# Token sums and first norms spread one to an LSTM step; the last three batches' sums and output norms moved to VectorE

**Trace summary.** How to read it: one execution, slowest core, us unless ns; L and a number is a source line. 1 busy time by engine, 2 the same in 40 slices (tenths; PEclk the granted TensorE clock), 3 DMA queues, 4 the chain that set the end, 5 groups by cost and what they waited for, 6 DMA issues and landing times. The chain is left out here.

```text
span 571.2 us, 12634 instructions
## 1 busy us (share of the span) xinstructions
PE 539.4 (94%) x3711; PEld 438.7 (77%) x3711; DVE 448.1 (78%) x1271; ACT 438.6 (77%) x1089; POOL 323.5 (57%) x376
## 2 busy tenths in 40 slices
PE   7799998988999999999999999899999999999983
PEld 6799997655777789888877777777877877777761
DVE  1467775788777877777765788799999999999982
ACT  2477775888666676675856655699999999999992
POOL 2355552466534442423322567658888888888646
PEclk8899999999999999999999999999999999999998
DMA  7900000000000000000000000001111111111101
GB/s 199 290 5 1 1 2 1 1 1 1 0 1 0 1 2 1 1 0 1 0 2 0 1 9 11 29 21 38 48 46 38 37 55 37 37 46 46 49 20 37
DMA packets 18727, 15.91 MB, mean 28 GB/s; under 512 B 1248, under 2 KB 16000, under 8 KB 18688
## 3 DMA queue, kind: packets, MB, share of 16 engines
q1 hardware_dynamic: 18048, 15.14, 9.0%
q10 hardware_dynamic: 640, 0.28, 0.2%
HBM read 7.03 MB, written 4.19 MB: 20 GB/s over the span
## 5 line engine op out<-in xcount | busy, mean ns | idle before, releaser
L1026 ACT ACTIVATE prob<-prob,neg_max 128x256 f32<-128x256 f32 x256 | 140.6, 585 | 0.1
L500 ACT ACTIVATE gate<-bank,bias_half 128x512 f32<-128x512 f32 (+2 forms) x164 | 107.6, 674 | 11.0 <-DVE hid L621 8.3
L386 POOL TENSOR_TENSOR ax_lo<-hid,ax_hi 128x512 fp32r<-128x512 f32 (+2 forms) x32 | 48.1, 1503 | 87.5 <-DVE ax_hi L625 87.5
L666 PE MATMUL bank<-h_hi,w_hi 128*128 128x512 f32 (+2 forms) x230 | 92.6, 402 | 5.3 <-ACT gate L500 4.4
L1077 DVE CUSTOM_DVE_ANT_0 prob<-bank,masked 128x256 f32<-128x256 f32 x256 | 91.5, 414 | 3.3 <-PE bank L1156 3.3
L668 PE MATMUL bank<-h_hi,w_lo 128*128 128x512 f32 (+2 forms) x230 | 90.9, 395 | 0.0
L667 PE MATMUL bank<-h_lo,w_hi 128*128 128x512 f32 (+2 forms) x230 | 90.8, 395 | 0.0
L386 POOL TENSOR_TENSOR h_lo<-hid,h_hi 128x512 fp32r<-128x512 f32 (+2 forms) x34 | 53.9, 1585 | 58.8 <-DVE h_hi L625 58.8
L621 DVE SCALAR_TENSOR_TENSOR hid<-gate,h1b 128x512 f32<-128x512 f32 (+2 forms) x66 | 54.7, 828 | 41.3 <-ACT h1b L507 20.8
L507 ACT ACTIVATE h1b<-cell 128x512 f32<-128x512 f32 (+2 forms) x66 | 39.8, 616 | 60.4 <-DVE cell L611 47.5
L1026 ACT ACTIVATION_READ_ACCUMULATOR prob<-prob,neg_max 128x1 f32 x256 | 71.0, 278 | 0.0
(11 more groups left out here) (131 smaller groups left out, 1303.9 us busy)
## 6 DMA issues: line engine op xcount, KB each, us to landing
adj_nat<-res SPq DMA_DIRECT2D x32, 128.0 KB, 2.0
out_dram<-result SPq DMA_DIRECT2D x32, 128.0 KB, 1.8
res<-in_x_dram SPq DMA_DIRECT2D x1, 512.0 KB, 7.8
adj_nat<-in_adj_dram SPq DMA_DIRECT2D x1, 256.0 KB, 3.2
res<-in_x_dram SPq DMA_DIRECT2D x1, 256.0 KB, 5.6
wqkv<-in_L_gnn_W_dram SPq DMA_DIRECT2D x1, 192.0 KB, 8.6
graph_rows<-in_L_gnn_Wg_dram ACTq DMA_DIRECT2D x2, 64.0 KB, 5.1
graph_rows<-in_L_gnn_bg_dram ACTq DMA_DIRECT2D x2, 64.0 KB, 6.3
```

What stands on the lines that cost most here:

```text
L386: pool.tensor_tensor(dst, full, hi.bitcast(F32), ALU.subtract).then_inc(lo_done[slot], 1)
L500: act.activation(gate[:, slot, g, w], bank[:, bank_of(p, seq, slot, g), w], ACT.Tanh, bias=b, scale=1.0 if g == 2 else 0.5).then_inc(gate_ ...
L666: pe.matmul(out_ap, lhs_hi, rhs_hi, start=start, stop=False)
L1026: ins = act.activation(p, p, ACT.Exp, scale=-1.0, bias=neg_max[:, slot, col:col + 1], accum_out=prob_sum[:, slot, col:col + 1])
```

**Starting point.**

| | before |
|---|---|
| median of 3 runs | 572.82 us (572.06 to 572.98) |
| profiled execution: its time, its span | 572.98 us, 571.2 us |
| TensorE matmul busy | 539.4 us (94%) |
| VectorE busy | 448.1 us (78%) |
| ScalarE busy | 438.6 us (77%) |
| GpSimd busy | 323.5 us (57%) |
| last iteration of the LSTM, positions 2 to 7 | about 322 to 360 us |
| first attention scores of the rounds | 360.68 us |
| last VectorE attention output (batch 31) | 562.95 us |
| last GpSimd instruction (norm of batch 31) | 568.31 us, for 0.61 us |

**Computes.**

```python
def _L0_gnn_ref(x, adj, Wg0, bg0, Wg1, bg1, Wih, Whh, bih, bhh):
    h = jax.nn.relu(jnp.einsum('ts,bsh->bth', adj, x @ Wg0 + bg0))
    h = jax.nn.relu(jnp.einsum('ts,bsh->bth', adj, h @ Wg1 + bg1))
    for p in range(1, MAX_SKIP + 1):
        nw = Tv // p
        wins = h[:, :nw * p, :].reshape(Bv * nw, p, Hd)
        last = _lstm_last(Wih[p - 1], Whh[p - 1], bih[p - 1], bhh[p - 1], wins)
        h = h.at[:, jnp.arange(nw) * p + (p - 1), :].set(last.reshape(Bv, nw, Hd))
    return h
...
x = _layernorm(x + _L0_gnn_ref(x, adj, ...), axis=-1)      # y, the first norm
x = _layernorm(x + _L1_gnn_ref(x, L1_gnn_W, adj), axis=-1)  # the output norm
```

**Patch.** In the LSTM's last iteration, GpSimd makes one token sum at each of the positions 0, 1, 2, 3 and 5 (before: two at 0, two at 2, one at 4), and the norms of batches 0, 1 and 2 at positions 4, 6 and 7 (before: 3, 4 and 7). What TensorE and VectorE do at each position is as before.

In the rounds, the sum with the attention, its moments and the output norm of batches 29, 30 and 31 are made by VectorE: sum and moments in the round of the attention output, the norm at the start of the next round. GpSimd only raises the variance to the power -0.5. For batch 31 two of the four transposed heads go to two other PSUM banks, so that TensorE doesn't wait there for VectorE's copies.

```diff
                 def early(position):
-                    if position in (0, 2):
+                    if position < 4:
                         sum_parts(position)
-                        sum_parts(position + 1)
-                    if position in (3, 4):
-                        normalise(position - 3)
-                    if position == 4:
+                    if position in (4, 6):
+                        normalise(position // 2 - 2)
+                    if position == 5:
                         sum_parts(4)
                     if position == 7:
                         normalise(2)
...
+            LATE = 3
+            LAST = B - LATE
+
+            def late(n):
+                return isinstance(n, int) and LAST <= n < B
+
+            def turned_bank(n, h):
+
+                if isinstance(n, int) and n == B - 1 and h >= 2:
+                    return h - 2
+                return PSUM_PT + h % 2
...
# GpSimd
-                    if here(r - OUT_LAG):
+                    if here(r - OUT_LAG) and not late(r - OUT_LAG):
...
-                    if here(r - 2):
+                    if late(r - 2):
+                        k = r - 2 - LAST
+                        pool.wait_ge(late_var_made, k + 1)
+                        pool.tensor_tensor(late_rstd[:, k], late_var[:, k], neg_half[:].broadcast_to([P, C]),
+                                           ALU.pow).then_inc(late_rstd_made, 1)
+                    elif here(r - 2):
...
# VectorE
+                def late_norm(n):
+                    k, slot = n - LAST, n % 2
+                    dve.wait_ge(late_rstd_made, k + 1)
+                    dve.wait_ge(out_written[slot], 8 * n - (8 if slot else 0))
+                    for c in range(C):
+                        ins = dve.tensor_scalar(result[:, slot, c, :], res[:, n * C + c, :],
+                                                late_moments[:, k, c, 0:1], late_rstd[:, k, c:c + 1],
+                                                ALU.subtract, ALU.mult)
+                    ins.then_inc(late_out_normed, 1)
 
                 def batch_round(r, slot):
                     nxt = 1 - slot
+                    if late(r - 3):
+                        late_norm(r - 3)
...
+                    if late(r - 2):
+                        n, k = r - 2, r - 2 - LAST
+                        dve.wait_ge(attn_made, n + 1)
+                        dve.tensor_tensor(tokens_of(n), tokens_of(n), attn[:, slot], ALU.add).then_inc(late_sum_made, 1)
+                        dve.wait_ge(late_sum_made, k + 1)
+                        for c in range(C):
+                            ins = dve.bn_stats(late_stats[:, k, c, :], chunk_of(n, c))
+                        ins.then_inc(late_sum_stats, 1)
+                        dve.wait_ge(late_sum_stats, k + 1)
+                        for c in range(C):
+                            ins = dve.bn_aggr(late_moments[:, k, c, :], late_stats[:, k, c, :])
+                        ins.then_inc(late_moments_made, 1)
+                        dve.wait_ge(late_moments_made, k + 1)
+                        dve.tensor_scalar(late_var[:, k], late_moments[:, k, :, 1], EPS, None,
+                                          ALU.add).then_inc(late_var_made, 1)
...
# TensorE
                         if h < 2:
                             wait(pe, probT_act, n * 2 - 1 + h)
-                        else:
+                        elif turned_bank(n, h) >= PSUM_PT:
                             pe.wait_ge(probT_dve, n * 2 + h - 1)
```

More of the change, by code:

```diff
@@ L886, in graph_kernel @@
             probT = sb("probT", [P, HEADS, C, T], F32, st)
+            late_stats = sb("late_stats", [P, 3, C, 6], F32, st)
+            late_moments = sb("late_moments", [P, 3, C, 2], F32, st)
+            late_var = sb("late_var", [P, 3, C], F32, st)
+            late_rstd = sb("late_rstd", [P, 3, C], F32, st)
             oT = sb("oT", [P, T], F32, st)
@@ L895, in graph_kernel @@
             sum_made = sem("sum_made", st)
+            late_sum_made = sem("late_sum_made", st)
+            late_sum_stats = sem("late_sum_stats", st)
+            late_moments_made = sem("late_moments_made", st)
+            late_var_made = sem("late_var_made", st)
+            late_rstd_made = sem("late_rstd_made", st)
             sum_stats = sem("sum_stats", st)
             out_normed = sem("out_normed", st)
+            late_out_normed = sem("late_out_normed", st)
             out_written = [sem(f"out_written{s}", st) for s in range(2)]
@@ L940, in moment_columns, with sums_in_rounds @@
             def moment_columns(r):
-                return slice(0 if here(r + LEAD - 1) else C, 2 * C if here(r - SUM_LAG) else C)
+                return slice(0 if here(r + LEAD - 1) else C, 2 * C if sums_in_rounds(r) else C)
+            def sums_in_rounds(r):
+                return here(r - SUM_LAG) and not late(r - SUM_LAG)
             def moment_rounds(r):
-                return r + LEAD if not isinstance(r, int) or r < B + SUM_LAG else 0
+                return r + LEAD if not isinstance(r, int) or r < LAST + SUM_LAG else 0
+            LATE = 3
[6 more added lines that the diff above has]
+                return PSUM_PT + h % 2
             def some(count):
@@ L962, in batch_round @@
                         n = r - OUT_LAG
-                        sp.wait_ge(out_normed, n + 1)
+                        if late(n):
+                            sp.wait_ge(late_out_normed, n + 1 - LAST)
+                        else:
+                            sp.wait_ge(out_normed, n + 1)
                         sp.dma_start(out_v[:, bass.ds(n * C, C), :], result[:, slot]).then_inc(out_written[slot], 16)
@@ L1034, in probT_copy @@
                         wait(act, s_o, n)
-                        act.activation(probT[:, h].rearrange("p c t -> p (c t)"), bank[:, PSUM_PT + h % 2, :],
+                        act.activation(probT[:, h].rearrange("p c t -> p (c t)"), bank[:, turned_bank(n, h), :],
                                        ACT.Copy).then_inc(probT_act, 1)
@@ L1085, in probT_copy @@
                         dve.tensor_copy(probT[:, h].rearrange("p c t -> p (c t)"),
-                                        bank[:, PSUM_PT + h % 2, :]).then_inc(probT_dve, 1)
+                                        bank[:, turned_bank(n, h), :]).then_inc(probT_dve, 1)
+                def late_norm(n):
[7 more added lines that the diff above has]
+                    ins.then_inc(late_out_normed, 1)
                 def batch_round(r, slot):
                     nxt = 1 - slot
+                    if late(r - 3):
+                        late_norm(r - 3)
                     if here(r):
@@ L1107, in batch_round @@
                         dve.wait_ge(inv_made, r - 1)
-                        wait(dve, sum_made, r - 3)
+                        wait(dve, sum_made, min(r - 3, LAST) if isinstance(r, int) else r - 3)
                         dve.tensor_tensor(attn[:, slot].rearrange("p c (h d) -> p (c h) d", d=HD),
@@ L1117, in batch_round @@
                             "p (c d) -> p c d", d=D), 0.5, tokens_of(n), ALU.mult, ALU.add).then_inc(s_y, 1)
-                    if here(r - SUM_LAG):
+                    if sums_in_rounds(r):
                         n = r - SUM_LAG
@@ L1169, in prob_transposes @@
                             for c in range(C):
-                                last = pe.transpose(bank[:, PSUM_PT + h % 2, kc * T + c * P:kc * T + (c + 1) * P],
+                                last = pe.transpose(bank[:, turned_bank(n, h), kc * T + c * P:kc * T + (c + 1) * P],
                                                     prob[:, slot, c, h, kc * P:(kc + 1) * P], ident[:])
```

**After the run.** New time over old: 1.0045, so close to no change.

The kernel became slower: the ratio of its time to the kernel before is 1.0045, with a 95% interval of 1.0032 to 1.0057. The medians are 574.26 us (571.92 to 576.57, 22 runs) after and 571.36 us (569.35 to 572.98, 22 runs) before. The profiled execution of after took 574.46 us, with a span of 572.7 us (before: 572.98 and 571.2 us). The medians differ by 2.90 us; the ratio gives about +2.6 us (0.0045 x 571.36, from 1.8 to 3.3 us by its interval). The three runs of before that were known ahead lie near the top of its range.

The account below looks back on a forecast made before the run. TensorE was taken to set the pace in the LSTM's last iteration. Rounds beginning about 4.7 us later and a norm ending about 1.7 us earlier gave +3.0 us: 575.8 us, range 573.4 to 577.8.

Parts of the forecast that it names:

- The second sum later by 1.9 us at position 2: LSTM's last iteration, position 2: sum 1, made behind slot 1's low part, delays TensorE's transposes by about 1.9 us.
- 1 us more at position 4 and 1.5 us at position 6, for sums 3 and 4: LSTM's last iteration: sums 3 and 4 follow low parts of positions 3 and 5, costing 1 us and some 1.5 us.
- Two norms ahead of the last low part would fill the delay and not add to it: LSTM's end: two norms of 3.1 us each precede the last low part, where one stood, roughly filling the delay.
- The tail 1.7 us earlier: Kernel's end: batch 31's norm needs about 3.4 us after its output, delayed nearly 1 us; it ends about 1.7 us earlier.
- The way to the other side: LSTM: quicker VectorE and low parts keep TensorE's waits near 1 us in all; about 571.5 us; faster by over 0.2%: 0.09.

**Why the prediction was nearly right, and where its steps were off.**

The prediction said 575.8 us, +3.0 us over before, as the sum of +4.7 us in the LSTM's last iteration and -1.7 us at the end. Measured were 574.26 us and a ratio of 1.0045, about +2.6 us. The direction and the main mechanism held: GpSimd's later sums make TensorE wait, and this costs more than the shorter end gives back. In the traces the two terms are +4.31 and -2.14 us.

The main cause of the slower kernel is that GpSimd's sums now stand behind low parts that TensorE doesn't yet need, while TensorE still wants them at the old place in its own order. At position 2 (a position is the turn of one of the two slots in a step of the LSTM's last iteration) TensorE stood idle for 3.02 us for the second sum, where it had waited 0.75 us, and its granted clock was 0.50 behind the wait. With only this reordering put into the kernel before, the ratio to it was 1.0070; with only the work moved to VectorE at the end (the tail), it was 0.9959.

- **The second sum later by 1.9 us at position 2.** Right in kind and a little small: it was 2.27 us (from the transposes of the first sum to position 3 in 3.65 us, before 1.38). The sum took 1.49 to 1.62 us where half of the pair had been 1.40, and the low part 1.64 us.
- **1 us more at position 4 and 1.5 us at position 6, for sums 3 and 4.** Mis-sized. With TensorE's wait at position 2 filled with idle products, so that the clock stays up, position 3 to 5 took 0.18 us more than before, and in the kernel after position 5 to 7 took 0.34 us more: 0.52 us together, where 2.5 were forecast. TensorE came later itself, and GpSimd's sums 3 and 4 took 1.10 and 1.09 us there, not 1.40. The waits were real though, only hidden behind the first one: with the second sum alone put back to its old place TensorE waited 1.84 us at position 4 for sum 3, and the LSTM part still took 3.69 us more than before (40.65 us, before 36.96).
- **TensorE's clock.** Missing in the prediction. Behind the 3.02 us of idleness the granted clock was 0.50 for part of position 3, which is 1.2 GHz, and the products of 512 columns started 0.43 us apart instead of 0.24. Filling the wait with idle products took 1.48 us off the next two positions while the second sum came as late as without them. The forecast terms for positions 2, 4 and 6 add up to 4.4 us; the 4.7 has 0.3 us more that no term gives. Measured, the part is 2.27 for the wait, 1.48 for the clock, 0.18 and 0.34 for the later positions and 0.04 from position 7 to the first scores: 4.31 us. That the missing clock made up for most of the 2.0 us of waits that didn't come was luck, and it made the sum better than its terms. The Trainium skill's page "TensorE: Matmul & The Clock Gate", Part 1: The HAM clock gate, states that the clock depends on how busy TensorE has recently been and knows only a half and a full level; the granted 0.50 and 1.00 of this trace agree.
- **Two norms ahead of the last low part would fill the delay and not add to it.** Right: from position 7 to the first attention scores it took 12.03 us, before 11.99. The last low part's input was there at 362.10 and GpSimd took it up at 362.53.
- **The tail 1.7 us earlier.** Mis-sized by 0.4 us. Batch 31's norm ended 3.30 us behind its attention output, where 3.4 us were forecast and 5.97 us were needed before; but that output came only 0.53 us later from the first scores on (202.80 us, before 202.27), not nearly 1 us. The tail gave 2.14 us.
- **The way to the other side, that quicker VectorE and low parts would keep TensorE's waits near 1 us.** It didn't come: the first wait alone was 3.02 us.

The three runs known ahead had a median of 572.82 us; with all 22 runs before has 571.36. So the predicted time started 1.46 us too high, and that is nearly all of what separates 575.8 from 574.26 us: the medians differ by 2.90 us, where 3.0 were forecast (the ratio gives 2.6).

**What to carry to other kernels.**

Work that is spread evenly over one engine's program still has to be ready where the engine that uses it wants it in its own order. When the producer is moved by a step and its consumer isn't, the wait moves into the engine that sets the pace: here 2.27 us at position 2. A wait of TensorE costs its length and, where the clock falls behind it, more: 1.48 us behind the 3.02 us here, and an estimated 1.5 us behind a wait of 1.84 us, as eight products there too started about 0.43 us apart instead of 0.24. So in these two cases the extra price did not shrink with the wait. One wait can hide a second one of the same kind: putting back one of two misplaced sums brought back 0.62 of 4.31 us.

**What the runs showed of the hardware that wasn't expected.**

TensorE's granted clock was 0.50 behind the idle stretch of 3.02 us in the kernel after, and behind one of 1.84 us with the second sum alone put back. It stayed at 1.00 behind waits of 0.75, 1.10 and 1.34 us in the kernel before, and behind the 0.36 us that were left with the wait filled. The length of a wait alone doesn't decide, though: in the graph layer, within the first 20 us, every trace has a wait of 2.74 or 2.75 us for VectorE. Behind it the clock was 0.50 for a time in four of the six traces (0.50 from 20 to 23 us before and after) and stayed at 1.00 in two, the one with the new tail alone and the one with the wait filled. So whether the fall at position 2 came in each timed run isn't shown; the medians, 574.26 us with the idle wait and 572.27 us with the wait filled, fit that it mostly did. Where the fall begins differs too: in the kernel after and with the second sum put back the low level shows from the third or fourth product behind the wait, with only the reordering in the kernel before already in the transposes behind it (0.69 us, where the kernel after has 0.44).

GpSimd and VectorE slow each other, and both showed it in these rows. In the kernel after, sum 0 took 1.62 us beside VectorE's work on the hidden state, and sum 2 took 1.09 us where VectorE stood idle. VectorE's product of two operands in the cell's update took 1.74 us beside GpSimd's low part and second sum, and 0.68 us elsewhere in the kernel after:

```profile
323.76 1.74 DVE L606 SCALAR_TENSOR_TENSOR hw<-gate,cell 128x512 f32<-128x512 f32 x1
...
334.01 0.68 DVE L606 SCALAR_TENSOR_TENSOR hw<-gate,cell 128x512 f32<-128x512 f32 x1
```

The Trainium skill's page "GPSIMD Engine Reference", section 1, Specifications, states that VectorE and GpSimd share their interfaces to SBUF (the on-chip memory of the tiles), with contention from VectorE's instructions that have two SBUF inputs; the lines above agree. The rows read as if one engine waited for the other's instruction to end: the product of 1.74 us ended at 325.50, 0.54 us behind the low part (324.96), and VectorE's next operation (1.34 us) at 326.95, 0.54 us behind the second sum (326.41). No run tests this by itself, and not every overlap shows it: GpSimd's power of 128x2 values at 345.28 took 0.71 us and VectorE's product beside it, at 345.34, 0.69 us, both as short as elsewhere.

In the kernel after, the cell's three operations at position 3 took 0.69, 0.68 and 0.69 us, before 1.34, 1.53 and 1.36 us. That isn't the work of the smaller sums alone: VectorE started them late, after idling 3.88 us for ScalarE's gates, when GpSimd's sum was over. With the second sum put back, so that VectorE wasn't late, the first two took 1.34 and 1.53 us again beside a single sum, and only the third 0.69. VectorE was not what TensorE waited for, before or after.

Left open: whether the sums can be spread without loss when TensorE's transposes move along with them, which was not tried, and what the two other PSUM banks for batch 31 add to the 2.14 us of the tail, as no run has them alone.
